# A transformer layer between two expert layers: the last routing steps moved later in the second expert pass, and a shorter pause before scatters

## What was changed

The number of scatters ahead of the second pass's sort goes from 10 to 6. The pause before each scatter of the first pass becomes 256 columns instead of 512. In the second expert pass the extra work of all three engines is assigned to other iterations: the last norm of VectorE from ahead of the pass into iteration 0, the routing of unit 3 from iterations 8 to 10 into 11 to 14.

```diff
--- before
+++ after
@@ -251,7 +251,7 @@
 
         helped = lambda n, h: n < STEPS - 1 and h % 2 == 0
         ln_turn = lambda k: max(k + 1, 0)
-        EARLY_SCATTERS = 10
+        EARLY_SCATTERS = 6
         LATE = 8
         ROUTE_TURN = SPLIT[1][0] - 1 + 3
 
@@ -392,7 +392,7 @@
                     pool.wait_ge(y_done, G + 1)
                     if G >= SCATTER_SEMS:
                         wait_scattered(pool, G - SCATTER_SEMS)
-                    pause(512 if layer_of(G) == 0 else 256)
+                    pause(256)
                     pool.indirect_dma_start(
                         x1 if layer_of(G) == 0 else out, bass.IndirectOffsetOnAxis(ap=ids_in_ring(G), axis=0),
                         in_ring(G, 0, D), None, bounds_check=NO_TOKEN - 1,
@@ -653,9 +653,10 @@
             for k in TURNS:
                 attention(k)
             expert_pass(1, {
-                0: lambda: normalise_output(8), 1: lambda: (output_copy(8), route_copy(STEPS + 5, 1, bank[4])),
-                2: lambda: normalise_routed(8), 4: lambda: route_copy(STEPS + 6, 0, bank[4]),
-                5: lambda: normalise_routed(9), 7: lambda: route_copy(STEPS + 7, 1, bank[4])})
+                1: lambda: route_copy(STEPS + 5, 1, bank[4]), 2: lambda: normalise_output(8),
+                3: lambda: output_copy(8), 4: lambda: normalise_routed(8),
+                6: lambda: route_copy(STEPS + 6, 0, bank[4]), 9: lambda: normalise_routed(9),
+                11: lambda: route_copy(STEPS + 7, 1, bank[4])})
 
 
         @block.vector
@@ -994,15 +995,13 @@
                 if k == ROUTE_TURN:
                     route(2)
             both = (OUTPUT, ROUTED + BATCH)
-            output_stats(8)
-            residual_stats(8)
-            turn_small(8, 0, SMALL + 1, *both)
             expert_pass(1, {
-                2: lambda: (gate(step(7)), router_bias(5)),
-                3: lambda: (residual_stats(9), turn_small(9, 0, 4, ROUTED, ROUTED + BATCH)),
-                4: lambda: turn_small(9, 4, SMALL + 1, ROUTED, ROUTED + BATCH), 5: lambda: router_bias(6),
-                8: lambda: (router_bias(7), route_choose(3)),
-                9: lambda: (route_read_counts(3), route_count(3), route_place(3)), 10: lambda: route_owners(3)})
+                0: lambda: (output_stats(8), residual_stats(8), turn_small(8, 0, SMALL + 1, *both)),
+                2: lambda: router_bias(5), 4: lambda: gate(step(7)), 5: lambda: residual_stats(9),
+                6: lambda: (turn_small(9, 0, 6, ROUTED, ROUTED + BATCH), router_bias(6)),
+                7: lambda: turn_small(9, 6, SMALL + 1, ROUTED, ROUTED + BATCH),
+                11: lambda: (router_bias(7), route_choose(3)), 12: lambda: (route_read_counts(3), route_count(3)),
+                13: lambda: route_place(3), 14: lambda: route_owners(3)})
 
 
         @block.tensor
@@ -1234,9 +1233,10 @@
             pe.wait_ge(qS_done, STEPS * PAIRS)
             route = lambda s: route_product(STEPS + s, s % 2, bank[4], 0)
             expert_pass(1, {
-                0: lambda: out_transpose(step(7)), 1: lambda: route(5), 2: lambda: out_product(step(7)),
-                3: lambda: route_transpose(step(6)), 4: lambda: route(6), 6: lambda: route_transpose(step(7)),
-                7: lambda: route(7), 8: lambda: route_counts(3)})
+                0: lambda: route(5),
+                2: lambda: out_transpose(step(7)), 4: lambda: (out_product(step(7)), route_transpose(step(6))),
+                5: lambda: route(6), 9: lambda: route_transpose(step(7)), 10: lambda: route(7),
+                11: lambda: route_counts(3)})
 
 
 def head_slopes():
```

## The program it belongs to

```python
def ffn(x):                                   # x: 4096 tokens x 128
    expert = argmax(x @ Wr.T + br, axis=-1)   # one of 8 experts per token
    h = relu(x @ W1[e].T + b1[e])             # 128 -> 512, for e = expert of the token
    return h @ W2[e].T + b2[e]                # 512 -> 128

def attn(x):                                  # 16 heads of 8, chunks of 128 rows
    q, k, v = silu(x @ Wq), silu(x @ Wk), silu(x @ Wv)
    o = lightning_attn(q, k, v, slopes)       # decayed linear attention, a carried 8x8 state a head
    o = layernorm(o) * gamma + beta
    return (o * sigmoid(x @ Wg1 @ Wg2)) @ Wo

x = x + 0.5 * ffn(layernorm(x))
x = x + attn(layernorm(x))
x = x + 0.5 * ffn(layernorm(x))
```

## Where the time went without the edit

| | before |
|---|---|
| median time of three runs | 491.72 us |
| lowest and highest | 486.86, 494.62 us |
| the profiled execution's own time | 494.62 us |
| its span | 492.8 us |
| mean granted TensorE clock | 0.854 |
| busy: TensorE, VectorE, ScalarE, GpSimd | 376.2, 349.3, 192.0, 312.2 us |

### Profiler output for the unedited kernel

One profiled execution on the slowest core, in us unless ns is written; L12 is line 12 of the kernel. 1 busy time (PEld: TensorE's weight loads), 2 busy tenths in 40 slices (PEclk: granted clock), 3 DMA queues, 4 the chain that ended last, 5 costly groups with the idle time before them and its releaser, 6 DMA issues.

```text
span 492.8 us, 10537 instructions
## 1 busy us (share of the span) xinstructions
PE 376.2 (76%) x2474; PEld 333.2 (68%) x2474; DVE 349.3 (71%) x1064; ACT 192.0 (39%) x590; POOL 312.2 (63%) x386
## 2 busy tenths in 40 slices
PE   5693599999998766869688796453688724999983
PEld 2593599999887545747567585343687713999983
DVE  3937377777766969799997979984678412778751
ACT  1270255555444222435626353103553201455540
POOL 1047899899857878585775848573034574566653
PEclk9555699999999979799997979695599755999988
DMA  8972676766830049000000000012445222567720
GB/s 246 288 316 72 206 213 187 224 202 187 248 105 11 16 144 238 2 0 2 1 1 0 1 2 0 6 62 90 120 117 149 88 86 83 161 177 205 203 86 6
DMA packets 54218, 56.08 MB, mean 114 GB/s; under 512 B 6828, under 2 KB 39881, under 8 KB 53904
## 3 DMA queue, kind: packets, MB, share of 16 engines
q1 hardware_dynamic: 48736, 45.85, 32.1%
q0 software_dynamic: 4992, 8.94, 5.1%
q10 hardware_dynamic: 432, 0.63, 0.4%
HBM read 39.69 MB, written 17.53 MB: 116 GB/s over the span
## 4 chain that ended last, share of the span: by engine, by line
PE 28%; issue 27%; POOL 20%; DVE 19%; DMA 2%; POOLq 1%; ACT 1%; DVEq 0%; ACTq 0%; SPq 0%
PE bank L1072 9%; POOL out_x L396 8%; PE bank L1062 8%; POOL slots_in L385 6%; POOL scratch L372 4%; PE bank L1120 3%; DVE o_in L878 2%; DVE st L665 2%; PE bank L1032 2%; PE bank L1026 2%; PE bank L1154 2%; POOL x L396 1%; DVE qS L869 1%; DMA br_sb<-in_br 1%; DVE tt L689 1%
## 5 line engine op out<-in xcount | busy, mean ns | idle before, releaser
L1062 PE MATMUL bank<-slot_xT,w_ring 128*128 128x128 f32 x736 | 107.5, 290 | 19.8 <-issue 11.0
L1062 PEld LDWEIGHTS bank<-slot_xT,w_ring 128*128 128x128 f32 x736 | 97.1, 204 | 23.6 <-issue 14.7
L385 POOL DMA_INDIRECT slots_in<-rows,slot_of x64 | 62.2, 972 | 49.1 <-DVE slot_of L791 33.0
L832 DVE TENSOR_SCALAR hT_b<-bank,b_cur 128x128 f32<-128x128 f32 x184 | 55.8, 345 | 36.8 <-remote 17.5
L372 POOL MEMSET scratch<- 128x512 f32 (+1 forms) x112 | 50.3, 450 | 49.7 <-DVE ring L839 45.1
L1120 PE MATMUL bank<-outer_all,decay_sb 128*128 128x256 f32 x256 | 72.3, 410 | 11.2 <-POOL outer_all L277 7.7
L1120 PEld LDWEIGHTS bank<-outer_all,decay_sb 128*128 128x128 f32 x256 | 50.3, 206 | 28.9 <-POOL outer_all L277 8.9
L1072 PE MATMUL bank<-w_sb,hT_a 128*128 x368 | 62.4, 294 | 8.4 <-issue 6.0
L524 ACT ACTIVATE hT_a<-bank,b_cur 128x128 f32<-128x128 f32 x184 | 57.5, 364 | 28.3 <-PE bank L1062 14.4
L277 POOL TENSOR_TENSOR outer_all<-qkv 128x512 f32<-128x512 f32 x60 | 63.2, 1080 | 6.4 <-ACT qkv L562 6.3
L1072 PEld LDWEIGHTS bank<-w_sb,hT_a 128*128 128x128 f32 x368 | 50.8, 200 | 12.8 <-issue 11.9
(11 more groups left out here) (119 smaller groups left out, 565.4 us busy)
## 6 DMA issues: line engine op xcount, KB each, us to landing
w_ring<-in_w1t SPq DMA_DIRECT2D x92, 256.0 KB
ring<-slots_in SPq DMA_DIRECT2D x92, 72.0 KB
slots_in<-fill SPq DMA_DIRECT2D x2, 1656.0 KB, 13.8
rows<-in_x SPq DMA_DIRECT2D x8, 256.0 KB, 6.5
w_sb<-in_w2t SPq DMA_DIRECT2D x1, 2048.0 KB
rows<-x SPq DMA_DIRECT2D x8, 256.0 KB, 5.8
slots_in<-fill SPq DMA_DIRECT2D x1, 1944.0 KB, 14.9
slots_in<-fill SPq DMA_DIRECT2D x1, 1368.0 KB, 8.7
```

Of the source, the lines that this page charges most:

```text
L385: pool.indirect_dma_start(slots_in[u], bass.IndirectOffsetOnAxis(ap=slot_of[u][:, t:t + 1], axis=0), row_of(unit.first + t), None).then_in ...
L832: last = nc.vector.tensor_scalar(hT_b[G % 2][:, f * P:(f + 1) * P], bank_b[:, f * P:(f + 1) * P], b1_cur[G % 2][:, 2 + f:3 + f], 0.0, ALU. ...
L1062: last = mm(to[:, f * P:(f + 1) * P], w1_ring[G % W1_BUFS][:, (2 * half + f) * P:(2 * half + f + 1) * P], slot_xT[G % 2][:, :], start=True ...
```

## On the chip

Slower: a run takes 3.2% more time than it did.

The changed kernel takes 504.22 us (median of 4 runs, 501.15 to 506.77); the kernel before, timed beside it, 489.38 us. The ratio is 1.0318 (95% interval 1.0217 to 1.0422): slower by about 15 us, past the upper end of the forecast range.

What follows compares the result with a forecast made beforehand. It took the second expert pass as the bound, through waits beside the last sort's dense indirect DMAs, not one engine. Savings of 2.5 + 1.5 = 4 us off 491.7, somewhat more if TensorE's clock stays up, gave 486 us, range 470 to 501.

Steps and rivals of the forecast that it cites:

- the price of the pause: First pass: 0.2 us saved per scatter, counted for the last eight scatters before the reload of x1, so 1 to 2 us.
- the other side: Denser indirect DMAs bring stalls, 5 us in first pass, 12 in second: 505 us; chance of slower by over 2% 0.20.
- The moved steps: Second expert pass: spreading VectorE's norms, gates and routing and starting the first tile before the last norm saves 2 to 3 us.
- The last sort: Second pass: slots known in iteration 13, not 9, yet the last group's sort starts near 390 us, about as now.
- the stall stays: Second pass: the 15 to 20 us lost beside the last group's sort remain, three tiles later in the pass.
- the scatters held back: Second pass: about ten drain behind the sort at about 1.45 us against nearly 2 us a tile, and cost nothing.

## Afterwards

### Why the prediction was wrong

The forecast was 486 us, 470 to 501, with 0.20 for slower by over 2%. It came out at 504.22 us.

**The main cause.** The shorter pause ahead of the first pass's scatters, the indirect DMAs that GpSimd issues, made the kernel slower. With the pause put back alone the kernel took 489.39 us (1.0049 of before); with the shorter pause as the only change it took 498.14 us (1.0245). GpSimd is behind the tiles when it begins to scatter at 80 us, so it waits for nothing and its pace is set by its own two instructions: a DMA of 0.97 us and the pause. At 1.67 us from one indirect DMA to the next the other engines ran undisturbed; at 1.46 us, from 81 to 101 us, VectorE met gaps of 1.9 to 3.4 us, ScalarE of 1.2 to 3.4 us and TensorE of 0.9 to 2.3 us between their steps, and the weight loads that SyncE issues waited 13.3 us in three waits, until GpSimd had caught up.

The size follows the spacing. The first read of the reloaded x1 by VectorE marks the end of the first pass and what hangs on it. Here it is before and after:

```profile
180.20 0.87 DVE L665 BATCH_NORM_STATS2 st<-rows 128x6 f32<-128x128 f32 x4 [4.85 <-DMA rows<-x]
192.53 0.87 DVE L666 BATCH_NORM_STATS2 st<-rows 128x6 f32<-128x128 f32 x4 [4.35 <-DMA rows<-x]
```

The same read in every kernel, one trace each, and the time from one tile to the next while GpSimd issued scatters without a wait (in brackets what the kernel was; "512 everywhere" has a pause of 512 columns ahead of every scatter and sort DMA but those of the first sort, "512 in the sorts" the same without the second pass's scatters):

| spacing of the scatters, us | start of that read, us | us a tile |
|---|---|---|
| 1.67 (before; pause put back; 512 everywhere; 512 in the sorts) | 180.20; 180.24; 177.25; 179.14 | 1.97; 1.96; 1.95; 1.94 |
| 1.65 (memset over 16 partitions) | 183.29 | 2.06 |
| 1.58 (384 columns) | 187.49 | 2.8 |
| 1.46 (changed; short pause alone) | 192.53; 191.02 | 6.4; 5.3 |

Traces at 1.67 us differ by 3 us among themselves, so the later read at 1.65 us is hardly outside the noise, and the others are well outside it. Not all of the loss at 1.46 us is gaps: the granted clock of TensorE, which had fallen in them, was 0.50 until 105 us, and tiles of 3.1 and 2.5 us followed the last gap (1.9 us at a clock of 1.00). At 1.58 us the clock stayed at 1.00.

**The failed step** is the price of the pause, which was entered as a pure saving: "The shorter pause takes 0.54 - 0.33 = 0.2 us from each scatter of the first pass", "so 1 to 2 us". As a saving it was there: from the start of ScalarE's last activations of the first pass to the read of x1 it took 180.20 - 152.00 = 28.2 us before and 192.53 - 165.26 = 27.3 us after, so 0.9 us. But those activations came 13.3 us later. The saving was counted and what the pause keeps off was left to a sentence about the other side, although the trace of before showed both ends: sort DMAs every 1.27 us with TensorE busy for 7.47 of 26 us, and scatters every 1.67 us with TensorE busy for 36.98 of 37 us. The new pace, about 1.45 us, was known from the memset's time and lay between the two. Whether it would behave like the one or like the other the rows did not say, and that deserved more than one chance in five.

**The other side** was named rightly in kind (denser indirect DMAs, 505 us), wrongly in its parts: 5 us in the first pass and 12 in the second, where 12.3 us (192.53 - 180.20) and 2.7 us were measured. The second is the time from the first to the last scatter of the second pass, 131.85 us after against 129.11 before, and it is no surer than a few us: in other traces the second pass took 129.86 us as changed and 125.92 us as before. That the total of 505 us lay so near the measured time was luck.

**The moved steps.** They were to save 2 to 3 us by spreading and by the earlier first tile. With the pause put back, the rest of the change measured 1.0049 of before (0.9999 to 1.0098): 0 to 5 us lost, not 2 to 3 won. The spreading itself did save: in the changed kernel the second pass finished its 14th tile 37.2 us after its first (363.13 to 400.30 us, starts of VectorE's last step on the tile), where before it finished the 11th after 33.5 us (356.23 to 389.70 us). That is three tiles more for 3.7 us, at 1.9 us a tile 2 us won. The stall took it back: the next two tiles took 33.0 us against 25.2 us.

**The last sort** was said to start "about as now". Counted from the first scatter of the pass it starts 32.7 us in (397.00 - 364.28) against 31.2 us, so this held. That the stall stays, three tiles later, also held: it set in with 14 tiles of the pass done and not 11. That the scatters held back "cost nothing" did not: GpSimd drains them at 1.46 us each right behind the sort, and the stall, which before ended about 6 us after the sort (414.4 against 408.5 us), now ends 16 us after it (432.8 against 417.0 us). Three tiles more done ahead of it give back about 6 us at 1.9 us each.

**Why the stall was not simply to be had back.** With a pause of 512 columns ahead of every scatter and every DMA of the last three sorts VectorE's gaps vanish and the time is still 491.12 us (1.0072 of before). TensorE then waits 18.6 us for the sorted rows, as the weights of earlier tiles are issued behind the first sorted slot, and the 40 scatters left run at 1.67 us to the end. With that pause in the sorts and the first pass only it is 493.94 us (1.0247 of before), as the scatters held back bring the gaps again. The stall beside the last sort covered a wait that lay right under it.

**What is open.** The runs show that the spacing of GpSimd's indirect DMAs decides, and in what grade; not what inside the chip delays the others. It isn't the load of the DMA engines as a whole: the worst stretches have a DMA share of 0.17 to 0.25, the undisturbed one 0.76, and beside the third sort, in attention, with few other transfers, the stall came too (VectorE busy for 9.90 of 10 us, then for 7.58 of 14), and it had come there before the change as well. It set in about ten DMAs into a sort at 1.27 us each, which would fit a backlog that first has to build up; this was not tried. Nor was it shown beyond doubt that the memset acts by its time alone: a pause that writes nothing was not tried, and the memset over 16 partitions cost more than its first pass explains (494.01 us, 1.0197 of before). Single traces also differ by up to 13 us in attention between the read of x1 and the first scatter of the second pass (166.1 us with the pause put back, at a granted clock of 0.99 from 185 to 300 us; 177.2 us before, at 0.91; 179.4 us with 512 columns everywhere), so that stage was priced by the timed runs only.

### What to carry to other kernels

An instruction that computes nothing may be holding a pace: before it is shortened, look at what its engine does back to back, and at the densest stretch of the same instructions elsewhere in the trace, as that is where the other engines may be heading if the pace rises. Here indirect DMAs on GpSimd want about 1.67 us from one to the next while others work. And a stall that covers another wait returns little when it is taken away: look for the wait that would end next, here the sorted rows, before counting the stall as gain.

### What the runs showed of the hardware

In this kernel, indirect DMAs of 128 rows that GpSimd issues one after another, closer than about 1.67 us, delay the other engines between their instructions, not within them: at 1.46 us VectorE's step stays at 0.61 us with gaps of 1.9 to 3.4 us before it. GpSimd itself is not slowed (0.97 us a DMA at any spacing), so its own rows don't show it; the sign is that gaps on several engines at once are put down to "remote", which is no engine of this core, while the DMA share falls (from 0.76 to 0.25). The loss in the first pass grows with the density: about 3, 7 and 11 to 12 us at 1.65, 1.58 and 1.46 us, in single traces. The gaps cost clock as well: with TensorE at 38 products instead of 141 from 85 to 101 us, its granted clock there was 0.50, the lower of the two levels, and 1.00 before.

The Trainium skill, page "SBUF — State Buffer", section "Who interferes with whom", says: "DMA never contends with a compute engine." For the time of a single instruction the traces agree (VectorE's pair of activations took 0.61 us in a stall and 0.60 us outside). The pace of the program is another matter: beside indirect DMAs every 1.46 us TensorE's matrix products from 80 to 117 us fell from 322 to 182. Whether any contention for memory is behind that, no run here shows.
